# An MLP with two experts: a third slot of 128 tokens for the minority, weights picked by a register offset

## What was changed

The MLP no longer computes both experts for every token. Each core counts the tokens of expert 0 and finds which expert has at most 128 of its 256 tokens, the minority. The minority's tokens are gathered into a third slot of 128 by products with a 0/1 matrix (`gathers`, `few_input_t`). Slots 0 and 1 are the two tiles, worked with the other expert's weights alone; slot 2 is worked with the minority's. TensorE loads two registers with the experts' offsets (`expert_offsets`), and the moving operands of gate, up and down are addressed by them (`of_slot`), for which the weights now lie expert by expert in SBUF. The slot's output stays fp32, and fp32 products with the turned 0/1 matrix put it back to the tokens' places (`few_scattered`, `add_few`); for the minority's tokens the factor of the tile's own output is zero (`many_half`). The calls of all engines are put in a new order. In the host's part only the order of the down weights in memory changes. The diff, cut:

```diff
...
+SLOTS = NT + 1
+LAST = NT
+EXPERT = KD * GU + UNITS * D
...
+        def gu_at(j, k):
+            return KD * 2 * WIDE * j + k * 2 * PARTS[j]
+        def down_at(n):
+            return KD * GU + n * D
...
+        def part_bank(u, j):
+            return (G(0), SC(0, 0), SC(0, 1))[j] if u == LAST else (SC(u, 0), SC(u, 1), G(u))[j]
+        def turned_bank(u, j):
+            return (SC(1, 0), G(0), SC(0, 0))[j] if u == LAST else (H(u), SC(u, 0), SC(u, 1))[j]
+        def input_bank(u):
+            return H(1) if u == LAST else G(u)
+        def down_bank(u):
+            return G(1) if u == LAST else H(u)
+        def scatter_bank(t):
+            return SC(t, 1)
         SC0, P0T, GM, XT, Q0 = SC(0, 0), SC(0, 1), SC(1, 0), SC(1, 1), H(1)
         CK, CV = SC(0, 0), SC(0, 1)
+        FEW = SC(0, 0)
...
+        def by_expert(w, at, n):
+            return w[:, :].rearrange("p (e n) -> p e n", e=E)[:, :, at:at + n]
...
         def part_count(t, j):
             return t * len(PARTS) + j + 1
+        def slot(x, u, k):
+            return x[:, k, 1, 0:P] if u == LAST else x[:, k, 0, tile(u)]
         def turned_parts(t, j):
@@ -221,8 +257,11 @@
         raw_in, w_hi_r, w_lo_r = (sems(n, RING) for n in "raw_in w_hi_r w_lo_r".split())
         zeroed, filled, scale_r, cq_w_r = sem("zeroed"), sem("filled"), sem("scale_r"), sem("cq_w_r")
...
-            def mlp_masked(t):
-                act.wait_ge(x3_r, t + 1)
-                for e in range(E):
-                    copy(masked[:, t, e, :], res[:, t, 0:D], pick[:, e, t:t + 1]).then_inc(mi_r, 1)
-            def mlp_high(t):
-                act.wait_ge(mit_mm, t + 1)
-                for k in range(KD):
-                    copy(t_hi[:, k, :, tile(t)], ps[:, G(t), k * E * P:(k + 1) * E * P].rearrange("p (e n) -> p e n", e=E),
-                         ln[:, 3, k:k + 1]).then_inc(mit_hi_r, 1)
-            def tanh_part(t, j):
-                act.wait_ge(gu_mm, part_count(t, j))
-                act.wait_ge(norm_half_r, t + 1)
-                act.activation(h_part(t, j), ps[:, part_bank(t, j), 0:PARTS[j]], ACT.Tanh, scale=norm_half[:, t:t + 1]
-                               ).then_inc(th_r, 1)
+            def mlp_high(u):
+                act.wait_ge(mit_mm, u + 1)
+                for k in range(KD):
+                    copy(slot(t_hi, u, k), ps[:, input_bank(u), k * P:(k + 1) * P], ln[:, 3, k:k + 1]).then_inc(mit_hi_r, 1)
+            def tanh_part(u, j):
+                act.wait_ge(gu_mm, part_count(u, j))
+                if u < LAST:
+                    act.wait_ge(norm_half_r, u + 1)
+                else:
+                    act.wait_ge(few_norm_r, 1)
+                act.activation(h_part(u, j), ps[:, part_bank(u, j), 0:PARTS[j]], ACT.Tanh,
+                               scale=norm_half[:, u:u + 1] if u < LAST else few_norm[:, :]).then_inc(th_r, 1)
+            def scatter_out():
+                act.wait_ge(turned_few_mm, 1)
+                copy(scatter[:, :, :], ps[:, H(0), 2 * P:4 * P].rearrange("p (t n) -> p t n", t=NT)).then_inc(scatter_r, 1)
+            def few_output():
+                act.wait_ge(down_mm, 2)
+                act.wait_ge(few_factor_r, 1)
+                copy(few_out, ps[:, down_bank(LAST), 0:D], few_factor[:, :]).then_inc(few_out_r, 1)
             def split_h(t, j):
                 act.wait_ge(ht_mm, part_count(t, j))
@@ -538,50 +582,57 @@
             cctx_t_out(0)
             probs_t_out(1, 1, 0)
             probs_t_out(1, 1, 1)
-            mlp_masked(0)
+            mlp_high(0)
             squares_x3(0)
-            mlp_high(0)
             cctx_t_out(1)
             split_chunk(10)
+            tanh_part(0, 0)
             squares_x3(1)
-            tanh_part(0, 0)
-            mlp_masked(1)
-            split_chunk(12)
+            scatter_out()
             split_h(0, 0)
             tanh_part(0, 1)
             mlp_high(1)
-            split_chunk(11)
+            split_chunk(12)
             tanh_part(0, 2)
-            split_chunk(13)
             split_h(0, 1)
             tanh_part(1, 0)
+            mlp_high(2)
+            split_chunk(11)
             tanh_part(1, 1)
+            split_h(0, 2)
             tanh_part(1, 2)
+            split_chunk(13)
+            tanh_part(2, 0)
+            split_h(1, 0)
             split_chunk(14)
-            split_h(0, 2)
-            split_h(1, 0)
+            tanh_part(2, 1)
             split_h(1, 1)
+            tanh_part(2, 2)
             split_h(1, 2)
+            split_h(2, 0)
+            split_h(2, 1)
+            split_h(2, 2)
+            few_output()
...
+            def few_of_two():
+                dve.wait_ge(few_mm, 1)
+                dve.tensor_scalar(few_is1[:, :], ps[:, FEW, NT:NT + 1], float(TOK // 2), None, ALU.is_le).then_inc(few_is1_r, 1)
+            def few_ranks():
+                dve.wait_ge(rank_mm, 1)
+                dve.tensor_copy(few_rank[:, :], ps[:, FEW, 0:NT]).then_inc(rank_r, 1)
             def bias_low():
...
@@ -767,16 +827,15 @@
                 hi, lo, turned = turned_parts(t, j)
                 lo_part(lo, turned, hi).then_inc(h_lo_r, 1)
+            def add_few(t):
+                dve.wait_ge(scattered, t + 1)
+                dve.tensor_tensor(res[:, t, 0:D], ps[:, scatter_bank(t), 0:D], res[:, t, 0:D], ALU.add).then_inc(x3_few, 1)
             def result(t):
+                dve.wait_ge(x3_few, t + 1)
                 dve.wait_ge(out_factor_r, t + 1)
-                dve.wait_ge(down_mm, t + 1)
-                weighted_sum(res[:, t, 0:D], ps[:, H(t), 0:D], out_factor[:, 0, t:t + 1], res[:, t, 0:D]).then_inc(y_v, 1)
-                dve.wait_ge(y_v, t + 1)
-                second = ps[:, H(t), D:2 * D]
-                if t == NT - 1:
-                    second = ps[:, G(t), 0:D]
-                    dve.wait_ge(down_mm, t + 2)
-                weighted_sum(y[:, t, :], second, out_factor[:, 1, t:t + 1], res[:, t, 0:D]).then_inc(y_r, 1)
+                dve.wait_ge(down_mm, (1, 3)[t])
+                weighted_sum(y[:, t, :], ps[:, down_bank(t), 0:D], out_factor[:, t:t + 1], res[:, t, 0:D]).then_inc(y_r, 1)
             fixed_columns()
...
             split_lo(0)
+            few_of_two()
             split_lo(1)
             fuse(0)
             fused_l(0)
+            few_ranks()
             split_hi(3)
             split_lo(2)
             split_lo(3)
@@ -826,28 +887,37 @@
             add_cross(1)
             mlp(0, 0)
             mlp_low(1)
...
             mlp(0, 1)
             mlp(0, 2)
-            h_low(0, 0)
+            h_low(0, 1)
             mlp(1, 0)
-            h_low(0, 1)
+            mlp_low(2)
             mlp(1, 1)
+            h_low(0, 2)
             mlp(1, 2)
+            mlp(2, 0)
+            h_low(1, 0)
             split_left_lo()
-            h_low(0, 2)
-            h_low(1, 0)
+            mlp(2, 1)
             h_low(1, 1)
+            mlp(2, 2)
             h_low(1, 2)
+            h_low(2, 0)
+            h_low(2, 1)
+            h_low(2, 2)
+            add_few(0)
             result(0)
+            add_few(1)
             result(1)
         @block.gpsimd
         def _(pool):
             def split_lo(n):
-                _, rows, cols, hi, lo = chunks[n]
+                hi, lo = chunks[n][3:]
                 pool.wait_ge(w_hi_r[n % RING], turn(n))
-                pool.tensor_tensor(lo, stage[0:rows, n % RING, 0:cols], f32(hi), ALU.subtract).then_inc(w_lo_r[n % RING], 1)
+                pool.tensor_tensor(lo, raw(n), f32(hi), ALU.subtract).then_inc(w_lo_r[n % RING], 1)
             def root(n, t):
                 pool.wait_ge(sq_r[n], t + 1)
@@ -858,9 +928,42 @@
                 pool.wait_ge(rms_r[3], t + 1)
                 pool.tensor_scalar(norm_half[:, t:t + 1], rms[:, 3, t:t + 1], 0.5, None, ALU.mult).then_inc(norm_half_r, 1)
-                pool.wait_ge(half_r, 1)
-                pool.tensor_scalar(out_factor[:, :, t], pick_half[:, :, t], rms[:, 3, t:t + 1], rms[:, 3, t:t + 1],
...
+            def few_factors():
+                pool.wait_ge(few_norm_r, 1)
+                pool.tensor_scalar(few_factor[:, :], few_norm[:, :], few_norm[:, :], 2.0, ALU.mult, ALU.mult
+                                   ).then_inc(few_factor_r, 1)
+            def before_mask():
+                pool.wait_ge(idle_set, 1)
+                pool.affine_select(out=before[:, :], in_=f32(idle[:, 0:P]), pattern=[[-1, P]], compare_op=ALU.is_ge,
+                                   fill=1.0, base=0, channel_multiplier=1).then_inc(before_set, 1)
+            def places():
+                pool.iota(place[:, :], pattern=[[1, P]], base=0, channel_multiplier=0).then_inc(place_set, 1)
+            def few_tokens():
+                pool.wait_ge(few_is1_r, 1)
+                pool.wait_ge(pick_v, 1)
+                pool.tensor_scalar(few[:, :], pick[:, 0, :], few_is1[:, :], None, ALU.is_equal).then_inc(few_r, 1)
```

(198 more changed lines are left out.)

71 lines of the change are left out of this document (28 added, 43 removed).

## The computation

```python
def block(x, ctx, types):                        # x (32, 64, 256)
    x = rms_norm(x + sigmoid([x, mc] @ W_gate + b) * mc)     # mc: attention of x over ctx @ W_mem
    vm = zeros(types.shape, bool)                # the expert of each token
    vm[:, :-1] = (types[:, :-1] == 1) & (types[:, 1:] == 1)
    q, k, v = split(where(vm, n(x) @ v_qkv, n(x) @ l_qkv))   # n: rms_norm with a weight
    x = x + where(vm, a @ v_dense, a @ l_dense)  # a: causal attention with rotary q, k
    x = x + cross_attention(n(x), ctx) @ cdense
    mi = n(x)
    v_out = (silu(mi @ v_gate) * (mi @ v_up)) @ v_down       # 256 -> 688 -> 256
    l_out = (silu(mi @ l_gate) * (mi @ l_up)) @ l_down
    return x + where(vm, v_out, l_out)           # all fp32
```

## Where the time went without the edit

| | before |
|---|---|
| time, median of 3 runs | 84.06 us (84.05 to 84.46) |
| span of the profiled execution, slowest core | 82.4 us |
| PE busy | 76.7 us (93%), 617 instructions |
| PE weight loads busy | 62.0 us (75%) |
| DVE busy | 42.5 us (52%) |
| ACT busy | 48.5 us (59%) |
| POOL busy | 30.2 us (37%) |
| granted TensorE clock, core 0 | 0.998 |
| HBM read, written | 8.12 MB, 0.26 MB |

### Profiler output for the unedited kernel

How to read it: one execution, slowest core, us unless ns; L and a number is a source line. 1 busy time by engine, 2 the same in 40 slices (tenths; PEclk the granted TensorE clock), 3 DMA queues, 4 the chain that set the end, 5 groups by cost and what they waited for, 6 DMA issues and landing times.

```text
span 82.4 us, 1644 instructions; the slowest of 8 cores (80.9 to 82.4 us)
## 1 busy us (share of the span) xinstructions
PE 76.7 (93%) x617; PEld 62.0 (75%) x617; DVE 42.5 (52%) x118; ACT 48.5 (59%) x117; POOL 30.2 (37%) x36
## 2 busy tenths in 40 slices
PE   3999999999999899999987999999999999999960
PEld 3997775767978678878845697688898788877950
DVE  2002996699698976046955442242429054741720
ACT  6025438486999867859998768941996122801000
POOL 3700000002303940006808996399389930000000
PEclk9999999999999999999999999999999999999999
DMA  0968999703994023000000087741200000000011
GB/s 0 287 116 278 308 297 291 292 14 88 275 404 193 4 56 127 0 0 0 0 8 0 4 251 179 215 171 17 110 0 0 0 0 0 0 8 0 15 48 64
DMA packets 3321, 8.48 MB, mean 103 GB/s; under 512 B 369, under 2 KB 882, under 8 KB 3314
## 3 DMA queue, kind: packets, MB, share of 16 engines
q1 hardware_dynamic: 3314, 8.38, 32.7%
HBM read 8.12 MB, written 0.26 MB: 102 GB/s over the span
## 4 chain that ended last, share of the span: by engine, by line
PE 74%; ACT 9%; DMA 8%; DVE 3%; SPq 2%; issue 1%; DVEq 0%
PE ps L930 62%; DMA w_l<-in_w_gate_m 8%; PE ps L1171 5%; ACT gu_hi L294 3%; PE ps L1072 3%; ACT ckblk L294 2%; DVE top L707 2%; PE ps L1261 2%; ACT ctx_hi L294 1%; DVE kblk L702 1%; ACT sm L422 1%; DVE y L590 1%; ACT t_hi L294 1%; SPq L265 1%; ACT res L294 0%
## 5 line engine op out<-in xcount | busy, mean ns | idle before, releaser
L850 POOL TENSOR_TENSOR gu_lo<-stage,gu_hi 128x1024 fp32r<-128x1024 f32 (+1 forms) x6 | 12.8, 2146 | 8.1 <-ACT gu_hi L294 8.1
L930 PE MATMUL ps<-idle 128*128 128x256 f32 x33 | 9.5, 403 | 1.4 <-DVE idle L593 1.4
L930 PE MATMUL ps<-gu_hi,t_hi 128*128 128x512 f32 (+1 forms) x24 | 9.4, 391 | 0.1
L930 PE MATMUL ps<-gu_lo,t_hi 128*128 128x512 f32 (+1 forms) x24 | 8.9, 371 | 0.0
L854 POOL TENSOR_TENSOR rms<-mean_sq,minus_half 128x1 f32<-128x1 f32 x6 | 3.4, 559 | 14.3 <-ACT sm L309 9.9
L930 PEld LDWEIGHTS ps<-idle 128*128 128x128 f32 x33 | 6.8, 263 | 2.3 <-DVE idle L593 1.4
L707 DVE TENSOR_REDUCE top<-ps 128x8 fp32r<-128x512 f32 x8 | 5.2, 687 | 3.2 <-PE ps L930 3.2
L850 POOL TENSOR_TENSOR down_lo<-stage,down_hi 128x1024 fp32r<-128x1024 f32 (+1 forms) x3 | 6.0, 2030 | 1.5 <-ACT down_hi L294 1.5
L930 PE MATMUL ps<-gu_hi,t_lo 128*128 128x512 f32 (+1 forms) x24 | 6.0, 371 | 0.0
L930 PE MATMUL ps<-down_hi,h_hi 128*128 128x256 f32 (+1 forms) x18 | 5.8, 329 | 0.0
L930 PE MATMUL ps<-qkv_hi,t_hi 128*128 128x512 f32 (+1 forms) x16 | 5.7, 357 | 0.0
(11 more groups left out here) (177 smaller groups left out, 184.1 us busy)
## 6 DMA issues: line engine op xcount, KB each, us to landing
stage<-in_w_gu SPq DMA_DIRECT2D x4, 512.0 KB, 6.0
stage<-in_w_qkv SPq DMA_DIRECT2D x4, 384.0 KB, 8.7
stage<-in_w_down SPq DMA_DIRECT2D x2, 512.0 KB, 4.0
stage<-in_w_gu SPq DMA_DIRECT2D x2, 352.0 KB, 3.4
stage<-in_w_dense SPq DMA_DIRECT2D x1, 512.0 KB, 10.0
xw<-in_xw SPq DMA_DIRECT2D x1, 384.0 KB, 3.5
w_late<-in_w_late SPq DMA_DIRECT2D x1, 384.0 KB, 6.0
gxf<-in_gxf SPq DMA_DIRECT2D x1, 314.0 KB, 6.3
```

Source lines behind the costliest of these rows:

```text
L850: pool.tensor_tensor(lo, stage[0:rows, n % RING, 0:cols], f32(hi), ALU.subtract).then_inc(w_lo_r[n % RING], 1)
L930: return pe.matmul(o, lhs, rhs, start=start, stop=stop, skip_group_check=True)
```

## Expected

TensorE was taken to limit the kernel from about 52 us to the end. Savings of 6.6 us against 4.3 us of added work and waits gave about -2.3 us, or 81.8 us, range 79.5 to 85.0.

## Timing with the edit

The edit cost 2.1% of the run time.

| | before | after |
|---|---|---|
| time, median | 84.22 us (84.05 to 84.46) | 86.02 us (85.95 to 86.11) |
| ratio | | 1.021, 95% interval 1.018 to 1.024 |
| span of the profiled execution, slowest core | 82.4 us | 84.0 us |
| spans of the eight cores | 80.9 to 82.4 us | 81.4 to 84.0 us |
| PE busy, instructions | 76.7 us, 617 | 76.0 us, 628 |

The change is slower, by 1.8 us. The page of the slowest core of the changed kernel has TensorE's busy share (PE) and granted clock (PEclk), both in tenths for 40 equal slices of the span, and the chain of waits that ended last, as follows. The chain answers to that of the earlier trace rows.

The account below looks back on a forecast made before the run.

Parts of the forecast that it names:

- can hide behind the warming products: Early stage: loading the two offset registers was taken to be covered by TensorE's warming products, with no time added.
- The strongest way to the other side: MLP: register arithmetic needing 0.05 us a product over 105 narrow products adds 5 us, giving 86.5 us; slower overall 0.19.
- products addressed by a register: Some 100 products take a register offset; unhidden sequencer cost 0 to 1 us, taken as 0.3 us.
- gate, up and down products: MLP: one expert per slot saves 3.7 us on gate and up, and 2.0 us on down products.
- masked copies, transposes of the input: MLP input: dropping two masked copies and four of eight transposes saves some 0.9 us.
- third slot turned, gathered, put back: Added transposing, gathering, one-column and scatter-turning products cost about 2 us; two fp32 products of 256 columns 0.6 us.
- waits in the MLP: Denser products uncover waits for low down weights from POOL and the third slot's turned part via ACT and DVE; 1 us.
- behind the last down product: Kernel's end: one more DVE addition before the last result, about 0.45 us.

## Afterwards

### Why the prediction was wrong

The prediction was 81.8 us, faster by 2.3 us; measured was 86.02 us against 84.22 us.

**Main cause: the load of two registers.** The prediction said that loading the two offset registers early "can hide behind the warming products". It failed there. The two loads with their register arithmetic and bounds check hold TensorE's sequencer, the part that hands instructions to the array, for 1.5 us, and the warming products left in this stage stand behind the loads, where they can't cover them. The loads wait for values that POOL writes late on the cores where its operation collides with DVE's weight split (0.98 us in place of 0.21 us); the array then runs out of queued products and stands idle for 0.77 to 0.81 us. Three profiled executions had the loads in this place (the changed kernel, the same with loads that nothing uses, and the same with zero MLP inputs). On the six of their cores with such a gap the granted clock went from 2.4 to 1.2 GHz for 3.4 us; on the five with a gap of 0.50 to 0.53 us it stayed. In the six, POOL's first operation met the split (0.98 to 1.02 us), in the five its second (0.76 to 0.92 us). The length of a gap alone doesn't decide: an idle of 1.01 us at 9.3 us, in a wait for a transfer, left the clock up:

```profile
10.30 0.91 PE L1038 MATMUL ps<-w_l,xw 128*128 128x256 f32 x3 [1.01 <-DMA w_l<-in_w_gate_m]
```

In the profiled execution of the changed kernel the two cores so slowed end at 83.5 and 84.0 us, the others at 81.4 to 82.1 us, and the slowest core is the metric. That it is this: with the MLP's inputs set to zero and the loads in their place the kernel took 85.76 us, with the same loads 8 us later, behind 2 us of queued products, 83.71 us; with loads that nothing uses the half clock was there on 13 of 32 cores (eight in each of four executions), with constants and no loads on 0 of 48.

**A second clock loss behind the first.** With the loads removed or moved and true inputs the kernel still took 86.2 us. Cores in pairs then ran at a granted clock of 0.81 from 57.5 us to the end, and their MLP took 27.7 to 28.0 us in place of 25.3 to 25.4 us. It was there in 22 of the 23 executions of the three kernels without early loads (constants, later loads, constants with the output put back earlier), in three of four with early loads that nothing uses, and in one of 33 of the kernel before. It depends on the values: with zero MLP inputs and the same instructions as with constants it was gone in nine of ten executions (83.76 us); in the tenth all eight cores were lowered, two of them from 8 us on, long ahead of the MLP. The kernel before, with its inputs unmasked and the same sequence of instructions, had it in two of four executions. Before the change one of two experts' inputs was zero for 210 to 243 of the 256 tokens of a core, so about half of the gate and up products worked mostly on zeros. After it a third of them do, those of the third slot, which holds only the other 13 to 46 tokens among its 128. That this is why the change brings the lower clock fits the runs but isn't shown, as unmasked inputs alone, with no product mostly on zeros, brought it less often than the change. In the four executions of the changed kernel itself with true inputs no core had it; why is open, and so it is no part of the measured 1.8 us. The Trainium skill, TensorE: Matmul & The Clock Gate, Part 1, tells of a peak-current limiter that sets the clock to 13/16 when several cores of a die run dense products, and does not trip on all-zero operands. Its level and its zero operands agree with the runs (0.81; none in 19 of 20 executions with zero MLP inputs and late or no loads). The page has it for a whole die; here two cores of a die ran at a mean clock of 0.941 while the other two stood at 0.995 and 1.000, and the measurement decides.

**The strongest way to the other side was wrong as well.** It named register arithmetic at each product, 5 us and 86.5 us. The time is close by accident: products addressed by a register start every 0.23 us (512 columns) and 0.12 us (256), as before, and constants in place of registers made the MLP only 0.1 us shorter (25.3 against 25.4 us).

**The gain at full clock was mis-sized by a factor of four or more.** The forecast was 2.3 us; zero inputs with late loads gave 0.47 us (83.71 against 84.18 us), with constants 0.35 us. Even that flatters the change, as zero inputs made the MLP itself shorter, 25.15 us in place of 25.4 us; the one execution with constants, true inputs and all cores near full clock took 84.17 us against 84.11 us. By stages, on cores at full clock:

| stage | forecast | measured |
|---|---|---|
| gate, up and down products | -5.7 us | pace as assumed |
| masked copies, transposes of the input | -0.9 us | -0.26 us between the cross attention's addition to tile 0 and the first gate product, and some 0.2 us in the MLP |
| third slot turned, gathered, put back | +2.6 us | +3.5 us: 1.40, 1.25, 0.21 and 0.67 us |
| products addressed by a register | +0.3 us | +0.1 us |
| waits in the MLP | +1.0 us | what is left: some +1.4 us |
| MLP, first gate to last down product | | 26.34 to 25.40 us, -0.94 us |
| behind the last down product | +0.45 us | 2.74 to 3.31 us, +0.57 us |

The 1.4 us is what is left between -0.94 us and the sum of the savings (5.7 + 0.2 us), the 3.5 us of new work and the 0.1 us of the registers; the array's idle time in the MLP is 0.85 us in all, 0.32 us of it inside the 1.40 us of the third slot's turning, and the rest of the waiting shows only as longer steps between the starts of products that the trace counts as busy, such as 0.42 us in place of 0.23 us. Two terms carry most of the miss, the new work (0.9 us more) and what was to be saved on copies and transposes (0.4 us less), with the waits behind them (0.4 us more). An fp32 product runs as two instructions in the trace, so four gathering products are eight, 0.11 us each, and not four. As for the waits, TensorE was busy for all 26.34 us before; shorter gate parts leave ACT and DVE less time between them, so it waits for them after. The tail is DVE's order: two additions and two results in a row. Putting the output back six products earlier took 0.56 us off the mean span of the cores at full clock.

Outside the profiled span the change adds some 0.3 us too: the time less the longest span is 1.78 us before and 2.06 us with zero inputs, on average. What that is is open.

### What to carry to other kernels

Ask of a register load not what it costs but how much work the array has queued when it starts, on the unluckiest core: 1.5 us of sequencer time is free behind 2 us of queued products, and cost 2 us of the whole kernel where the queue held less than 1 us of work. Removing products that multiply zeros may change the granted clock of those that stay, which the runs suggest and don't show; look at the granted clock of all cores before and after, with true values. And when a TensorE with no idle time gets less to do, recount the waits for ACT and DVE part by part before booking the saved columns.

### What the runs showed of the hardware

- Loading one register on TensorE from SBUF took a TENSOR_LOAD of 0.31 to 0.51 us, register operations of 0.16 to 0.17 us and a bounds check of 0.02 to 0.03 us; two took 1.5 us with the steps between.
- Products whose moving operand is addressed by a register start as close together as others, 0.12 us for 256 columns; some 105 of them made the MLP 0.1 us longer (25.4 against 25.3 us).
- An idle of the array of 0.77 to 0.81 us near 15 us was followed by 3.4 us at half clock on six of six cores, one of 0.50 to 0.53 us in the same place on none of five, and one of 1.01 us at 9.3 us on another core didn't bring it.
- A POOL operation on one element took 0.98 us when it began just behind the start of DVE's subtraction of two SBUF tiles, and ended within 0.1 us of the subtraction's end, else 0.21 us.
- The granted clock has a level of 0.81 that came on pairs of cores, and far more often with true MLP inputs (22 of 23 executions) than with zeros (1 of 20).
